# Layer 2's detour through DRAM: rows by place and probabilities laid out by partition, each skewed read one run of 896 floats a partition

**Profile.** One profiled execution on the slowest core, in us unless ns is written; L12 is line 12 of the kernel. 1 busy time (PEld: TensorE's weight loads), 2 busy tenths in 40 slices (PEclk: granted clock), 3 DMA queues, 4 the chain that ended last, 5 costly groups with the idle time before them and its releaser, 6 DMA issues. The chain is left out here.

```text
span 480.2 us, 8555 instructions; the slowest of 8 cores (472.3 to 480.2 us)
## 1 busy us (share of the span) xinstructions
PE 421.8 (88%) x2933; PEld 303.6 (63%) x2958; DVE 320.7 (67%) x806; ACT 264.1 (55%) x665; POOL 75.0 (16%) x146
## 2 busy tenths in 40 slices
PE   3899999999999978989787877878969999999984
PEld 2466756766779557988555655656735667777543
DVE  1589898999874746588693879797344567672116
ACT  3455767776666465566223867878523422115870
POOL 2114334235213102131261100000010000000000
PEclk9999999999999989899878889999987999999997
DMA  5976000000000090000068999999698560000000
GB/s 120 274 160 176 23 22 3 22 24 3 21 23 22 25 289 17 3 0 1 23 187 209 248 262 247 280 249 258 162 257 252 140 91 1 1 1 6 1 0 23
DMA packets 66905, 49.54 MB, mean 103 GB/s; under 512 B 7271, under 2 KB 62619, under 8 KB 66715
## 3 DMA queue, kind: packets, MB, share of 16 engines
q1 hardware_dynamic: 65294, 46.62, 37.0%
q0 software_dynamic: 704, 1.59, 1.3%
q10 hardware_dynamic: 864, 0.79, 0.6%
HBM read 30.81 MB, written 18.09 MB: 102 GB/s over the span
## 5 line engine op out<-in xcount | busy, mean ns | idle before, releaser
L2280 ACT ACTIVATE d_hid<-d_pX 128x512 f32<-128x512 f32 x32 | 18.9, 599 | 44.9 <-PE d_pX L2351 44.9
L1767 ACT ACTIVATE c_prob<-c_pS,c_low 128x128 f32<-128x128 f32 (+1 forms) x64 | 34.9, 545 | 15.6 <-DVE c_low L1669 15.3
L1882 PE MATMUL c_pT<-c_ident,c_prob 128*128 128x128 f32 x160 | 30.0, 287 | 7.9 <-ACT c_probT L1774 4.4
L2351 PE MATMUL d_pX<-d_xnT,wup 128*128 128x512 f32 x64 | 32.1, 614 | 0.3 <-ACT d_hid L2280 0.3
L2362 PE MATMUL d_pX<-d_wdown,d_hid 128*128 128x128 f32 x224 | 30.3, 284 | 0.0
L2362 PEld LDWEIGHTS d_pX<-d_wdown,d_hid 128*128 128x128 f32 x224 | 27.6, 196 | 1.9 <-issue 1.0
L1026 PE MATMUL a_pG<-a_projected,a_wg 128*128 128x512 f32 x48 | 25.6, 614 | 3.4 <-DVE a_act_in L532 3.4
L2299 ACT ACTIVATE d_probT<-d_pX 128x512 f32<-128x512 f32 (+1 forms) x48 | 20.9, 565 | 8.4 <-PE d_pX L2395 5.0
L757 ACT ACTIVATE a_prob<-a_pS,a_low 128x128 f32<-128x128 f32 (+3 forms) x32 | 16.9, 528 | 15.4 <-DVE a_low L544 15.4
L1033 PE MATMUL a_pU<-a_projected,a_wu 128*128 128x512 f32 x48 | 24.8, 599 | 0.1
L2201 DVE TENSOR_REDUCE d_low<-d_pY 128x1 f32<-128x256 f32 (+3 forms) x42 | 19.5, 485 | 7.6 <-PE d_pY L2339 7.5
(11 more groups left out here) (452 smaller groups left out, 1132.1 us busy)
## 6 DMA issues: line engine op xcount, KB each, us to landing
band_dram<-c_prob SPq DMA_DIRECT2D x32, 192.0 KB, 5.0
c_rel<-rel_dram SPq DMA_DIRECT2D x26, 192.0 KB, 4.8
rel_dram<-c_by_place SPq DMA_DIRECT2D x16, 256.0 KB, 5.2
c_band<-band_dram SPq DMA_DIRECT2D x16, 256.0 KB, 5.1
x_all<-x SPq DMA_DIRECT2D x8, 256.0 KB, 5.7
rel_dram<-a_beside SPq DMA_DIRECT2D x8, 256.0 KB, 3.7
ln_rows<-a_ln SPq DMA_DIRECT2D x8, 256.0 KB, 2.3
wup<-L_upT SPq DMA_DIRECT2D x8, 256.0 KB, 5.7
```

The costliest lines, as they stand in the source:

```text
L1767: act.activation(prob[:, h % 3, at_prob(n):at_prob(n) + k_of(n)], pS[:, n % SB, 0:k_of(n)], ACT.Exp, bias=low[:, n:n + 1], scale=-1.0, acc ...
L1882: last = pe.transpose(pT[:, bank_of["item", n], u * P:(u + 1) * P], prob[:, n // NT % 3, at_prob(n) + u * P:at_prob(n) + (u + 1) * P], ide ...
L2280: act.activation(hid[:, e % 2, c, :], up_bank(n), ACT.Gelu).then_inc(hid_made.sem, 1)
L2351: pe.matmul(up_bank(n), wup[:, e, c * P:(c + 1) * P], xnT[:, :], start=True, stop=True).then_inc(up_ready.sem, 1)
```

**Timings so far.**

| | before |
|---|---|
| median of 3 runs (lowest to highest) | 483.32 us (482.72 to 485.51) |
| the profiled execution, its time | 482.02 us |
| the profiled execution, span of its slowest core | 480.2 us (cores 472.3 to 480.2) |
| TensorE busy over the span | 421.8 us (88%) |
| VectorE busy | 320.7 us (67%) |
| ScalarE busy | 264.1 us (55%) |
| DMA packets | 66905, 49.54 MB |
| of the packets, under 2 KB | 62619 |

**Task.**

```python
rel = jnp.tril(idx[:, None] - idx[None, :])
rk = embk[rel]
rv = embv[rel]
att = jnp.einsum('bhtd,bhsd->bhts', q, k) * scale + jnp.einsum('bhtd,tsd->bhts', q, rk)
att = jnp.where(causal[None, None], att, -jnp.inf)
att = jax.nn.softmax(att, axis=-1)
y = jnp.einsum('bhts,bhsd->bhtd', att, v) + jnp.einsum('bhts,tsd->bhtd', att, rv)
```

**Change tried.** Both DRAM buffers are laid out by partition: the four tiles of one partition stand one behind another, each with 256 floats. In the row buffer a tile's 128 products are followed by 128 constants, which come from a host array (`L2_between`) instead of two memsets. The skewed read of the rows, before two DMAs for each head (by tiles for the first three heads, by windows of rows for the others), is one DMA of one run of 896 floats a partition; the read of the band, before four pieces of 128 floats a partition, is one run of 896 floats too, and `band` in SBUF grows to hold it. The two windows in which the band is stored keep their sizes. Layer 1 clears the row buffer with four DMAs instead of eight, and clears in addition the corners of the band buffer that the windows leave unwritten. `place_rest`, used only ahead of the loop, moves into the last buffer of `band`.

```diff
                     sp.dma_start(dst, src).then_inc(weights1_read, 16)
-
-                sp.wait_ge(*q4_set.at(7))
+                sp.dma_start(between[:, :], w["L2_between"]).then_inc(between_read, 16)
+
+                sp.wait_ge(*q4_set.at(5))
                 for dst, src in ups_weights:
                     sp.dma_start(dst, src).then_inc(ups_read, 16)
+                sp.wait_ge(between_read, 16)
                 for slot in range(kept.SLOTS):
-                    for n, at in enumerate((0, 2 * P)):
-                        one = beside[:, n * P:(n + 1) * P].unsqueeze(1).to_broadcast([P, NT, P])
-                        sp.dma_start(kept.rows(slot)[:, :, at:at + P], one).then_inc(cleared, 16)
+                    sp.dma_start(kept.rows(slot)[:, :, P:2 * P], between[:, :].unsqueeze(1).to_broadcast([P, NT, P])).then_inc(cleared, 16)
+                    for rows, cols in ((slice(0, P // 2), slice(kept.W - P // 2, kept.W)), (slice(P // 2, P), slice(0, P // 2))):
+                        sp.dma_start(kept.straight(kept.band_dram, slot)[rows, :, cols], between[rows, 0:P // 2].unsqueeze(1).to_broadcast([P // 2, NT, P // 2])).then_inc(cleared, 16)
...
-                sp.wait_ge(cleared, 16 * 2 * kept.SLOTS)
+                sp.wait_ge(cleared, 16 * 3 * kept.SLOTS)
...
-                pool.memset(beside[:, 0:P], 0.0).then_inc(q4_set.sem, 1)
...
-                pool.memset(beside[:, P:2 * P], BIG).then_inc(q4_set.sem, 1)
...
-        band, bandT = m.sb("band", [P, 3, NT, R]), m.sb("bandT", [P, 2, S])
...
+        band, bandT = m.sb("band", [P, 3, (NT - 1) * W + R]), m.sb("bandT", [P, 2, S])
+
+        place_rest = band[0:HD, 2, 0:R]
...
         def skewed(dram, h):
 
             whole = straight(dram, h)
-            return bass.AP(whole.tensor, whole.offset + 1, [[W + 1, P], [P * W, NT], [1, R]])
-
-        def by_distance(h, rows=slice(0, P), tiles=slice(0, NT), cols=slice(0, W)):
-
-            whole, pitch = kept.rows(h), kept.PITCH
-            return bass.AP(whole.tensor, whole.offset + P - 1 + rows.start * (pitch - 1) + tiles.start * P * pitch + cols.start,
-                           [[pitch - 1, rows.stop - rows.start], [P * pitch, tiles.stop - tiles.start], [1, cols.stop - cols.start]])
+            return bass.AP(whole.tensor, whole.offset + 1, [[NT * W + 1, P], [1, (NT - 1) * W + R]])
+
+        def by_distance(h):
+
+            whole = kept.rows(h)
+            return bass.AP(whole.tensor, whole.offset + P - 1, [[kept.PITCH - 1, P], [1, NT * W - P]])
...
-        rel_sent, rel_read = by_slot("rel_sent"), by_slot("rel_read", WINDOWS)
+        rel_sent, rel_read = by_slot("rel_sent"), by_slot("rel_read")
...
-                    sp.dma_start(kept.rows(k)[:, :, P:2 * P], by_place[:, k % 2, :, :]).then_inc(rel_sent[k % SLOTS].sem, 16)
+                    sp.dma_start(kept.rows(k)[:, :, 0:P], by_place[:, k % 2, :, :]).then_inc(rel_sent[k % SLOTS].sem, 16)
 
                 def read_rel(h):
 
                     sp.wait_ge(*of_head(rel_sent, h))
                     if h >= 3:
                         sp.wait_ge(*low_made.at(NT * (h - 2)))
-                    if h < 3:
-                        for tiles in (slice(0, NT // 2), slice(NT // 2, NT)):
-                            sp.dma_start(rel[:, h % 3, tiles, :], by_distance(h, tiles=tiles)).then_inc(rel_read[h % SLOTS].sem, 16)
-                    else:
-                        for rows, cols in windows():
-                            sp.dma_start(rel[rows, h % 3, :, cols], by_distance(h, rows=rows, cols=cols)).then_inc(rel_read[h % SLOTS].sem, 16)
+                    read = rel[:, h % 3, :, :].rearrange("p t c -> p (t c)")[:, P:]
+                    sp.dma_start(read, by_distance(h)).then_inc(rel_read[h % SLOTS].sem, 16)
...
-                    sp.dma_start(band[:, h % 3, :, :], skewed(band_dram, h)).then_inc(band_read[h % SLOTS].sem, 16)
+                    sp.dma_start(band[:, h % 3, :], skewed(band_dram, h)).then_inc(band_read[h % SLOTS].sem, 16)
...
-                        last = pe.transpose(pT[:, bank_of["band", h], t * P:(t + 1) * P], band[:, h % 3, t, :], ident[:, :])
+                        last = pe.transpose(pT[:, bank_of["band", h], t * P:(t + 1) * P], band[:, h % 3, t * W:t * W + R], ident[:, :])
...
+    out["L2_between"] = (BIG * (np.arange(P)[::-1][None, :] > np.arange(P)[:, None])).astype(np.float32)
...
-        self.PITCH = 3 * P
-        self.rel_dram = nc.dram_tensor("rel_dram", (self.SLOTS, NT * P * self.PITCH), F32).ap()
+        self.PITCH = NT * 2 * P
+        self.rel_dram = nc.dram_tensor("rel_dram", (self.SLOTS, P * self.PITCH), F32).ap()
...
     def straight(self, dram, slot):
-        return dram[slot % self.SLOTS, :].rearrange("(t p c) -> p t c", t=NT, c=self.W)
+        return dram[slot % self.SLOTS, :].rearrange("(p t c) -> p t c", t=NT, c=self.W)
 
     def rows(self, slot):
 
-        return self.rel_dram[slot % self.SLOTS, :].rearrange("(t p c) -> p t c", t=NT, c=self.PITCH)
+        return self.rel_dram[slot % self.SLOTS, :].rearrange("(p t c) -> p t c", t=NT, c=2 * P)
 
 
 def build(nc, w, result):
```

More of the change, by code:

```diff
@@ L251, in layers_0_and_1 @@
         wnat1, wnat2 = m.sb("wnat1", [P, 2 * HID4P + HID4]), m.sb("wnat2", [P, 2 * HID4P + HID4])
-        beside = m.sb("beside", [P, 2 * P])
+        between = m.sb("between", [P, P])
         wg1, wu1, wd1 = ffn_views(hT[0])
@@ L291, in layers_0_and_1 @@
         mix_bank = lambda k: (pP[:, 1, :], pF[:, :])[k % 2]
-        weights1_read, ffn1_read, ffn2_read, rows_read, cleared = [m.sem(n) for n in ("weights1_read", "ffn1_read", "ffn2_read", "rows_read", "cleared")]
+        weights1_read, ffn1_read, ffn2_read, rows_read, between_read, cleared = [m.sem(n) for n in ("weights1_read", "ffn1_read", "ffn2_read", "rows_read", "between_read", "cleared")]
         ups_read, wdn_read = m.sem("ups_read"), m.sem("wdn_read")
@@ L1355, in layer2 @@
         last_k, minus_last = m.sb("last_k", [P, 1]), m.sb("minus_last", [P, 1])
-        place_k, place_last, place_rest = m.sb("place_k", [HD, R]), m.sb("place_last", [HD, 1]), m.sb("place_rest", [HD, R])
+        place_k, place_last = m.sb("place_k", [HD, R]), m.sb("place_last", [HD, 1])
         place_p = [m.sb(f"place_p{j}", [HD, R], BF16) for j in range(3)]
```

**Forecast.** The prediction took the computing engines to bound layer 2's head loop, with the DMA just full beside them. It summed 483.3 + 2.0 (backlog let through) - 0.4 (shorter first reads) to about 485 us, range 479.5 to 490.

**Outcome.** The kernel now needs 1.0% more time.

The changed kernel takes 488.37 us (median of 13 runs) against 486.18 us for the kernel before, run beside it on the same chips. The ratio is 1.0101, 95% interval 1.007 to 1.0132: slower by 1.0%, or 4.9 us. Some executions of either kernel are longer because the cores of one die ran at a lower granted clock; the ratio leaves these out, so it is not that of the two medians. Single executions scatter by several microseconds (eleven of the thirteen of before lie between 480.9 and 490.1 us), so the ratio and the timed comparisons carry the size, and the traces carry the place. The profiled execution after took 489.04 us; its slowest core spans 487.3 us.

A forecast was written before the change was run, and what follows sets the result against it.

The forecast's parts named there:

- the direction: Whole kernel: slower, from 483.3 to about 485 us; chances 0.42 slower, 0.29 within 0.5%, 0.29 faster.
- which side of the trade weighs more: Layer 2's head loop: reads growing from 640 to 896 KB a head outweigh packets falling from 1,024 to 256.
- the price of a head: Layer 2's loop: DMA time of a head goes from 4.98 to 5.39 us, 0.41 us more.
- the engines set the pace: Layer 2's loop: TensorE, VectorE and ScalarE, busy 24 to 25 us of every 30, bound it; hardly anything waits for DMA.
- the term of 2 us: Layer 2's loop: the part of some 5 us of DMA backlog over twelve full heads let through as added time.
- most of the backlog is hidden: Layer 2's loop: about 5 us spare before a skewed read's use hides most of some 5 us backlog.
- just full beside the engines: Layer 2's loop: DMA share 0.99 to 1.00 at 262 to 264 GB/s, yet the DMA does not set the pace.
- the spare 5 us: Layer 2's loop: skewed reads are issued about 10 us before use and land in 4.9 us, leaving about 5 us.
- 0.4 us back there: Start of layer 2's loop: first reads shrink from 512 to 448 KB and carry 4.0 us of waits, returning about 0.4 us.
- layer 1's clearing is off the path: Layer 1: the changed clearing of the buffers lies off the path; no term in the sum.
- The strongest way to the other side: Layer 2's loop: dearer small packets let long runs relieve the DMA, about 480 us; faster had chance 0.29.

**Why the prediction was wrong.**

**The main cause.** The kernel is slower by 1.0% (ratio 1.0101, interval 1.007 to 1.0132) because reading each partition as one run adds 256 KB of unused floats a head (896 KB instead of 640 KB of reads) to DMA engines that had no time to spare in layer 2's loop over heads. With the same long runs cut to the old bytes, all else as changed, the kernel took 482.22 us, a ratio to before of 1.0018 (0.9993 to 1.0044), and of the 6.2 us that the change added to the loop (75.3 to 81.5 us, mean of the eight cores) 3.8 were gone. With 256 KB a head less than before and not one packet less, the kernel before fell to 476.0 us (0.985). Bytes move the time both ways.

**Right: the direction, and which side of the trade weighs more.** The forecast was 485 us from 483.3 us, slower by a little, because bytes added to full DMA engines weigh more than the packets saved. The measured move is 4.9 us in that direction, almost three times the 1.7 us forecast. The forecast gave slower a chance of only 0.42.

**Right within its means: the price of a head.** The prediction drew a line through two stretches of the trace (38.9 ns for 640 bytes, 148 ns for 2,897) and had a head's DMA time grow by 0.41 us. The two kernels' own loops give 39.8 ns for a packet of 634 bytes and 66.9 ns for one of 1,159, that is 0.0516 ns a byte and 7.1 ns a packet. By this line a head goes from 2,048 x 40.1 / 16 = 5.14 us to 1,280 x 70.5 / 16 = 5.64 us, 0.50 us more. The loop grew by 6.2 us, 0.39 us for each of 16 heads. The line is fitted to these two kernels alone: it puts a packet of 995 bytes (long runs with the old bytes) at 58.4 ns, where 63.5 were measured.

**Wrong: the step that failed is "the engines set the pace", and with it the term of 2 us, "most of the backlog is hidden".** The prediction took from one core that hardly anything waits for the DMA: VectorE 4.0 us for the skewed rows. That was the core that waited least; the mean of the eight is 7.3 us and core 3 has 10.5 us. A share of 1.00 was read as "just full beside the engines". With 256 KB a head less the loop shortened from 75.3 to 72.4 us and these waits fell to 2.3 us: the DMA engines were already part of what held the loop. They stood about level with the computing engines: taking 0.83 us of DMA time a head away shortened the loop by 0.18 us a head, and adding 0.50 us a head, by the line above, lengthened it by 0.39 us. So there was hardly a reserve to fill first: of a backlog that the prediction put at some 5 us it let 2 us through, and the loop grew by 6.2 us.

**Wrong within that step: the spare 5 us.** It was reckoned as 10 us from the issue of a skewed read to its use, less 4.9 us to landing. But both ends move when the DMA slows. The landing grew from 5.1 to 7.7 us on the mean of the eight cores. The issue came later too, since one in-order queue waits for each store to land before it reads it back: 15.6 us of such waits against 3.2 us before, on the mean of the eight cores (22.9 and 3.8 us on the two slowest cores). Store and read are in a chain, and both had become slower.

**Small or off: the other terms.** The prediction put the 4.0 us of waits for the rows at the start of the loop and expected 0.4 us back there. On the core that it read only 1.3 of them lie before 276 us, when nearly three heads are through, and on the mean of the eight cores the waits up to there went from 1.6 to 1.8 us: nothing came back. That layer 1's clearing is off the path agrees with the traces: the loop starts at 262.5 to 264.0 us in the kernels that have the new clearing, at 262.8 and 263.2 us in the two that do not. After the loop the changed kernel loses 1.3 us until the last band is transposed and gets 1.7 us back by the end; 1.1 of these come in the stretch at the end, where the trace of the kernel before (107.9 us) is longer than all the others (106.1 to 106.9 us).

**The strongest way to the other side** was that small packets cost more than the line says, so that long runs relieve the DMA, at 480 us. At equal bytes and in the same layout, 24,268 packets between 272 and 332 us and 15,435 packets both moved 256 GB/s, and the times differ by 0.4% in favour of the long runs, with intervals that overlap, while the loop was 0.6 us longer. Joining pieces of 512 and 768 bytes bought next to nothing.

**What stays open.** Bytes do not account for all of it: with the bytes of before the loop was still 77.1 us (short reads) and 77.7 us (long runs) against 75.3 us. The layout by partition alone, with short reads of the old bytes, took 485.51 us, 0.59% above before (0.21 to 0.97%), and its packets cost 41.6 ns instead of 39.8. One of its two windows of the rows starts one float later and its first three heads are read as long runs, which is a small part of the traffic. Rows 4,608 instead of 4,096 bytes apart left the packets at 41.6 ns, with a ratio of 1.0027 (0.9991 to 1.0064). So the layout may take a part of the loss, and the packets saved may give some back; the runs show neither surely, nor why. With only the band's read long (192 KB a head more) the ratio was 1.0163, above the 1.0101 of the full change, in another comparison; the times themselves were 488.8 and 488.37 us. TensorE's granted clock (1.00 is the upper of its two levels, 2.4 GHz), from 272 to 332 us on the mean of the eight cores, was 0.98 before (TensorE busy for 50.3 of the 60 us), 0.96 after (47.2 us) and 1.00 with 256 KB a head less (51.7 us). What it adds by itself was not tried.

**What to carry to other kernels.**

When the DMA share is about 1 through a loop, take the DMA engines as the limit until a run with fewer bytes says otherwise, and read the waits on all cores, not on the slowest alone: here the slowest core of before waited least for the rows. Before joining short reads into one run, price both sides at the loop's own rates: here a byte cost 0.0516 ns and a packet 7.1 ns, so skipping a gap pays as soon as it is longer than 7.1 / 0.0516, about 140 bytes (an estimate from this line, and rather too high, as 36% fewer packets at the same bytes bought almost nothing); the gaps in the band's reads were 512 bytes, those in the rows' reads 256.

**What was not expected of the hardware.**

With 36% fewer packets at the same bytes the DMA engines moved no more (256 GB/s both times), though the line through the loops of the kernels before and after (7.1 ns a packet, 0.0516 ns a byte) priced the saving at 768 x 7.1 / 16 = 0.34 us a head; the mean time of a packet, 63.5 ns for 995 bytes, is above the 58.4 ns of the line. And the cost of added bytes appeared at a wait for another transfer: in the new layout with short reads, with only the band's read made one long run (192 KB a head more), VectorE's waits for the skewed rows went from 9.8 to 15.3 us on the mean of the eight cores.
